# Latent attention: 32-column strips for the weighting, masks on the diagonal blocks only, one bank each for scores and transposed scores

### What does this kernel compute?

```python
def attention(x, W_dq, W_uq, W_dkv, W_uk, W_uv, W_o):     # x: 8, 256, 128
    k_eff = (W_dq.T @ W_uq.T @ W_uk).reshape(nh, hs, n_kvl)          # nh 16, hs 8, n_kvl 64
    v_eff = jnp.transpose((W_uv.T @ W_o.T).reshape(n_kvl, nh, hs), (1, 0, 2))
    c_kv = x @ W_dkv.T
    q = (x @ W_dq.T @ W_uq.T).reshape(B, T, nh, hs)
    q_lat = jnp.einsum('bqhd,hdl->bhql', q, k_eff)
    attn = jnp.einsum('bhql,bkl->bhqk', q_lat, c_kv) / sqrt(hs)
    attn = jnp.where(causal[None, None], attn, -jnp.inf)
    attn = jax.nn.softmax(attn, axis=-1)
    y_lat = jnp.einsum('bhqk,bkl->bhql', attn, c_kv)
    return jnp.einsum('bhql,hld->bqhd', y_lat, v_eff).reshape(B, T, C)
```

### What does the change do?

The weighting is done once a group instead of once a unit: four heads' values, padded to 32 columns each by GpSimd, are multiplied onto four strips of 32 output partitions, first all four for the first 128 keys, then all four for the second. The masks are added on the first and third 128-column block only. The scores have one bank pair and the transposed scores another, instead of two pairs that alternate. The masks of the transposed scores are issued at the head of each unit. The products of a unit's two heads are issued in alternation. Four probability buffers replace two, and the copy of the sums, the turning back and the normalising move to other units.

```diff
+        values = s.sb("values", [P, 2, H, ROW])
...
-        prob = [s.sb(f"prob{k}", [P, 2, 3 * P]) for k in range(2)]
-        vpad = s.sb("vpad", [P, 2, H, P])
+        prob = [s.sb(f"prob{k}", [P, 2, 3 * P]) for k in range(4)]
...
-        ps_s = [s.psum(f"s{k}", [P, 2, CH]) for k in range(2)]
+        ps_s, ps_st = s.psum("s", [P, 2, CH]), s.psum("st", [P, 2, CH])
...
-        PEEL = 3
+        PEEL = 4
...
             nc.gpsimd.memset(zeros[:], 0.0).then_inc(zeros_set, 1)
-
+            nc.gpsimd.memset(values[:, :, :, HS + 1:], 0.0)
+            pool.wait_ge(started, 1)
+            pool.wait_ge(v_read, 4)
+            need, done = tools(pool)
+
+            def place(b):
+                need("pv_done", b * G)
+                done(nc.gpsimd.tensor_copy(values[:, :, :, 0:HS + 1], val[:, bass.ds(b * 2, 2), :, :]), "v_placed")
+
+            place(0)
+            with pool.Fori(1, B) as b:
+                place(b)
...
+            def diagonal(o):
+                return o[:, 0:3 * P].rearrange("p (c x) -> p c x", c=3)[:, 0:3:2, :]
+
             def scores(b, u):
                 g = u // 2
                 need("got_k", b * G + g + 1)
-                need("exp_done", b * U + u - 1)
-                for i in range(2):
-                    nc.tensor.matmul(ps_s[u % 2][:, i, 0:3 * P], identb[:], causal3[:], start=True, stop=False, skip_group_check=True)
-                for i in range(2):
-                    r = slice(ROW * (2 * (u % 2) + i), ROW * (2 * (u % 2) + i + 1))
-                    o = ps_s[u % 2][:, i, :]
+                need("max_ready", b * U + u)
+                heads = [(slice(ROW * (2 * (u % 2) + i), ROW * (2 * (u % 2) + i + 1)), ps_s[:, i, :]) for i in range(2)]
+                for r, o in heads:
+                    nc.tensor.matmul(diagonal(o), identb[:], diagonal(causal3), start=True, stop=False, skip_group_check=True)
+                for r, o in heads:
                     nc.tensor.matmul(o[:, 0:P], qp[g % 2][r, 0:P], kp[g % 2][r, 0:P], start=False, stop=False, skip_group_check=True)
+                for r, o in heads:
                     last = nc.tensor.matmul(o[:, P:3 * P], qp[g % 2][r, P:T], kp[g % 2][r, :], start=False, stop=True, skip_group_check=True)
                 done(last, "s_done")
...
+            def mask_T(b, u):
+                need("exp_done", b * U + u)
+                for i in range(2):
+                    nc.tensor.matmul(diagonal(ps_st[:, i, :]), identb[:], diagonal(causal3T), start=True, stop=False, skip_group_check=True)
+
             def scores_T(b, u):
                 g = u // 2
                 need("q2_ready", b * U + u + 1)
-                for i in range(2):
-                    nc.tensor.matmul(ps_s[u % 2][:, i, 0:3 * P], identb[:], causal3T[:], start=True, stop=False, skip_group_check=True)
-                for i in range(2):
-                    r = slice(ROW * (2 * (u % 2) + i), ROW * (2 * (u % 2) + i + 1))
-                    o = ps_s[u % 2][:, i, :]
+                heads = [(slice(ROW * (2 * (u % 2) + i), ROW * (2 * (u % 2) + i + 1)), ps_st[:, i, :]) for i in range(2)]
+                for r, o in heads:
                     nc.tensor.matmul(o[:, 0:T], kp[g % 2][r, 0:P], q2[u % 2][r, :], start=False, stop=False, skip_group_check=True)
+                for r, o in heads:
                     last = nc.tensor.matmul(o[:, T:T + P], kp[g % 2][r, P:T], q2[u % 2][r, P:T], start=False, stop=True, skip_group_check=True)
                 done(last, "st_done")
 
-            def weigh(b, u):
-
-                need("exp_done", b * U + u + 1)
-                if u == 0:
-                    need("v_ready", b + 1)
-                if u % 2 == 0:
-                    need("sum_copied", b * G + u // 2)
-                for i in range(2):
-                    h = 2 * u + i
-                    first, final = h % GH == 0, h % GH == GH - 1
-                    nc.tensor.matmul(ps_o[:, 0:T], vpad[:, 0, h, :], prob[u % 2][:, i, 0:T], start=first, stop=False, skip_group_check=True)
-                    last = nc.tensor.matmul(ps_o[:, P:T], vpad[:, 1, h, :], prob[u % 2][:, i, T:T + P], start=False, stop=final, skip_group_check=True)
+            def weigh(b, g):
+
+                need("exp_done", b * U + 2 * g + 2)
+                need("sum_copied", b * G + g)
+                heads = [(ps_o[ROW * a:ROW * a + ROW], GH * g + a, prob[(2 * g + a // 2) % 4][:, a % 2, :]) for a in range(GH)]
+                if g == 0:
+                    need("v_placed", b + 1)
+                for o, h, p in heads:
+                    nc.tensor.matmul(o[:, 0:T], values[:, 0, h, :], p[:, 0:T], start=True, stop=False, skip_group_check=True)
+                for o, h, p in heads:
+                    last = nc.tensor.matmul(o[:, P:T], values[:, 1, h, :], p[:, T:T + P], start=False, stop=True, skip_group_check=True)
                 done(last, "pv_done")
...
             def unit(b, u, first=False, last_batch=False):
+                mask_T(b, u)
                 add_max(b, u)
                 if u + 1 < U:
...
                     rep(b, u // 2 + 1)
                 elif u % 2 == 0 and not last_batch:
                     rep(b + 1, 0)
-                if u % 2 and u >= 3:
-                    turn_back(b, (u - 3) // 2)
-                elif u == 1 and not first:
-                    turn_back(b - 1, G - 1)
-                if u:
-                    weigh(b, u - 1)
-                elif not first:
-                    weigh(b - 1, U - 1)
+                if u % 2:
+                    if u >= 3:
+                        weigh(b, (u - 3) // 2)
+                    elif not first:
+                        weigh(b - 1, G - 1)
+                else:
+                    if u >= 4:
+                        turn_back(b, u // 2 - 2)
+                    elif not first:
+                        turn_back(b - 1, G - 2 + u // 2)
 
             rep(0, 0)
             scores(0, 0)
             walk(pe, unit)
-            weigh(B - 1, U - 1)
+            turn_back(B - 1, G - 2)
+            weigh(B - 1, G - 1)
...
                 need("st_done", n + 1)
-                need("pv_done", n - 1)
-                done(nc.scalar.activation(prob[u % 2][:], ps_s[u % 2][:, :, 0:3 * P], ACT.Exp, scale=SC), "exp_done")
+                need("pv_done", b * G + u // 2 - 1)
+                done(nc.scalar.activation(prob[u % 4][:], ps_st[:, :, 0:3 * P], ACT.Exp, scale=SC), "exp_done")
...
-            nc.vector.memset(vpad[:], 0.0)
...
-                done(nc.vector.tensor_reduce(neg[u % 2][:, 0, :], ps_s[u % 2][:, :, 0:P], AX_X, ALU.max, negate=True), "neg_done")
-                done(nc.vector.tensor_reduce(neg[u % 2][:, 1, :], ps_s[u % 2][:, :, P:3 * P], AX_X, ALU.max, negate=True), "neg_done")
+                done(nc.vector.tensor_reduce(neg[u % 2][:, 0, :], ps_s[:, :, 0:P], AX_X, ALU.max, negate=True), "neg_done")
+                done(nc.vector.tensor_reduce(neg[u % 2][:, 1, :], ps_s[:, :, P:3 * P], AX_X, ALU.max, negate=True), "neg_done")
...
-            def place_values(b):
-                need("pv_done", b * U)
-                for a in range(GH):
-                    to = vpad[:].rearrange("p t (g a) c -> p t g a c", a=GH)[:, :, :, a, ROW * a:ROW * a + HS + 1]
-                    of = val[:, bass.ds(b * 2, 2), :, :].rearrange("p t (g a) e -> p t g a e", a=GH)[:, :, :, a, :]
-                    last = nc.vector.tensor_copy(to, of)
-                done(last, "v_ready")
-
             def copy_sums(b, g):
-                need("pv_done", b * U + 2 * g + 2)
+                need("pv_done", b * G + g + 1)
                 need("back_done", b * G + g)
...
             def unit(b, u, first=False, last_batch=False):
                 maximum(b, u)
-                if u == 1:
-                    if not first:
-                        copy_sums(b - 1, G - 1)
-                    place_values(b)
-                elif u % 2:
-                    copy_sums(b, (u - 3) // 2)
-                elif u >= 4:
-                    normalise(b, (u - 4) // 2)
-                elif not first:
-                    normalise(b - 1, G - 2 + u // 2)
+                if u % 2:
+                    if u >= 5:
+                        normalise(b, (u - 5) // 2)
+                    elif not first:
+                        normalise(b - 1, G - 2 + (u - 1) // 2)
+                else:
+                    if u >= 4:
+                        copy_sums(b, u // 2 - 2)
+                    elif not first:
+                        copy_sums(b - 1, G - 2 + u // 2)
 
             walk(dve, unit)
+            copy_sums(B - 1, G - 2)
             normalise(B - 1, G - 2)
             copy_sums(B - 1, G - 1)
             normalise(B - 1, G - 1)
```

(22 more changed lines are left out.)

### What did one profiled run look like?

How to read it: one execution, slowest core, us unless ns; L and a number is a source line. 1 busy time by engine, 2 the same in 40 slices (tenths; PEclk the granted TensorE clock), 3 DMA queues, 4 the chain that set the end, 5 groups by cost and what they waited for, 6 DMA issues and landing times. The chain is left out here.

```text
span 1117.4 us, 20696 instructions
## 1 busy us (share of the span) xinstructions
PE 826.8 (74%) x6848; PEld 641.8 (57%) x6849; DVE 581.9 (52%) x1379; ACT 419.4 (38%) x1162; POOL 285.5 (26%) x294
## 2 busy tenths in 40 slices
PE   1204768569997988979997655389999999952970
PEld 1202445348776767767786644247777777742970
DVE  4696454245553554534587664634555555570431
ACT  1002422145644553535455453233444444420430
POOL 0006537750110110111167774000000000005444
PEclk9556779879998999989999797589999999965895
DMA  2922315756666675675655431330000000001112
GB/s 55 397 115 71 118 59 145 188 180 197 181 176 217 201 199 167 193 230 153 172 142 147 126 91 35 124 136 1 0 0 0 0 0 0 1 3 55 48 50 73
DMA packets 87603, 124.14 MB, mean 111 GB/s; under 512 B 17752, under 2 KB 61408, under 8 KB 85984
## 3 DMA queue, kind: packets, MB, share of 16 engines
q1 hardware_dynamic: 68544, 95.29, 28.2%
q0 software_dynamic: 7168, 14.69, 4.5%
q10 hardware_dynamic: 11808, 13.11, 4.1%
HBM read 72.45 MB, written 50.59 MB: 110 GB/s over the span
## 5 line engine op out<-in xcount | busy, mean ns | idle before, releaser
L964 ACT ACTIVATE attn_sm<-attn_sm,attn_neg 128x128 f32<-128x128 f32 x256 | 99.5, 391 | 49.3 <-DVE attn_neg L1038 47.3
L347 POOL DMA_INDIRECT xs<-ln_xn,l_row x96 | 95.0, 990 | 53.9 <-issue 28.8
L1007 POOL TENSOR_TENSOR attn_sm<-attn_sm,attn_rc 128x512 f32<-128x512 f32 x34 | 35.3, 1039 | 285.7 <-DVE attn_rc L1042 285.7
L995 POOL DMA_INDIRECT ln_xn<-ys,l_row x96 | 93.8, 977 | 29.1 <-issue 22.7
L1496 POOL DMA_INDIRECT xs<-all_xn,all_slot x16 | 15.8, 989 | 290.8 <-DVE all_xn L1546 286.2
L1333 ACT ACTIVATE mla_prob<-mla_ps_s 128x768 f32<-128x768 f32 x64 | 51.9, 811 | 78.1 <-PE mla_ps_s L1253 78.1
L1266 PE MATMUL mla_ps_o<-mla_prob,mla_vpad 128*128 128x256 f32 x256 | 77.5, 385 | 0.0
L867 PE MATMUL attn_ps_a<-attn_we,attn_xT 128*128 128x128 f32 x320 | 48.1, 298 | 24.7 <-DMA attn_we<-in_picked 22.1
L1036 DVE TENSOR_TENSOR attn_sm<-attn_ps_s,l_masks 128x512 f32<-128x512 f32 x64 | 43.8, 684 | 35.5 <-PE attn_ps_s L893 35.5
L867 PEld LDWEIGHTS attn_ps_a<-attn_we,attn_xT 128*128 128x128 f32 x320 | 42.5, 205 | 32.6 <-issue 27.0
L1374 DVE TENSOR_REDUCE mla_neg<-mla_ps_s 128x2 f32<-128x256 f32 x64 | 27.2, 424 | 60.3 <-PE mla_ps_s L1235 59.7
(11 more groups left out here) (323 smaller groups left out, 2020.7 us busy)
## 6 DMA issues: line engine op xcount, KB each, us to landing
attn_we<-in_picked SPq DMA_DIRECT2D x160, 128.0 KB, 2.5
vrows<-attn_vb SPq DMA_DIRECT2D x64, 192.0 KB, 4.5
attn_v2s<-vrows SPq DMA_DIRECT2D x16, 768.0 KB
xs<-route_zeros SPq DMA_DIRECT2D x10, 1024.0 KB, 15.6
ys<-attn_yg SPq DMA_DIRECT2D x40, 256.0 KB, 3.1
attn_xg<-xs ACTq DMA_DIRECT2D x38, 256.0 KB, 3.2
all_pack<-in_pack SPq DMA_DIRECT2D x1, 4120.0 KB
attn_v2l<-vloc SPq DMA_DIRECT2D x32, 128.0 KB
```

The source lines that it names most:

```text
L347: pool.indirect_dma_start(out=xs, out_offset=bass.IndirectOffsetOnAxis(ap=row[:, q:q + 1], axis=0), in_=xn[:, q // PICKS, :], in_offset=No ...
L964: last = nc.scalar.activation(sm[n % 4][:, j, :], sm[n % 4][:, j, :], ACT.Exp, bias=neg[n % 4][:, j:j + 1], accum_out=tot[n % 4][:, j:j + 1])
L995: pool.indirect_dma_start(out=back[:, q % NT, :], out_offset=None, in_=ys, in_offset=bass.IndirectOffsetOnAxis(ap=row[:, n * K + k:n * K + ...
```

### How long did it take before?

| What | us |
|---|---|
| median of three runs | 1118.08 |
| the profiled execution's own time / its span | 1119.22 / 1117.4 |
| first and last start of the last product of a unit's transposed scores (L1253), 64 units | 750.9 and 978.7 |
| TensorE, ScalarE, VectorE busy between 860.00 and 980.00 (120.00 us) | 119.54, 50.52, 64.77 |

### What did the forecast say?

The loop was taken as bound by TensorE at 3.62 us a unit, then by latency at a mean of about 2.72. 64 x (3.62 - 2.72) = 58 us off 1118 gave 1060 us, range 1042 to 1084.

### What happened to the run time?

Run time went down by 4.8%.

The changed kernel took 1064.39 us, the median of four runs (1060.54 to 1066.53), beside 1117.68 us for the kernel before in the same job: a ratio of 0.952, 95% interval 0.949 to 0.956. That is 53.3 us less. Almost all of it came out of the loop over the units. The exponential of each unit tells the pace in the view of one tile, whose columns are the shortest, median and longest duration in ns and the first and last start in us.

The account below looks back on a forecast made before the run.

Parts of the forecast that it names:

- Strips side by side run at once: In the weighting, four overlapping strips take a group of four heads from 2.44 to about 0.7 us, 0.87 saved a unit.
- A ring through VectorE: Scores, reductions, small writes, the maximum's addition and next scores with masks: 1.43 + 0.16 + 0.26 + 0.75 = 2.6 us.
- The reason for the ring: With one bank for the scores, scores, reductions, small writes, addition and next scores form a ring of 2.6 us.
- The second ring, through the exponential: One transposed-score bank: addition 0.26, scores 0.75, transposed scores 0.38, exponential 0.811, waits 0.11, masks 0.22; 2.53 us.
- ScalarE's copies in every second unit: In even units two copies (0.369 and 0.484 us) follow the exponential, holding the next scores back some 0.3 us.
- TensorE's work: TensorE's work falls to about 2.5 us a unit, 2.4 if the paired strips of the scores overlap more.
- The masks' third block: Diagonal masks drop a third of 1536 columns, 0.2 us of TensorE's work.
- The way to the other side: Strips do not overlap; one-bank rings add 0.3 us of waits to 3.4: 3.7 us a unit, 1123 us; slower 0.02.

### Why was the prediction right, and where it was not?

**The main cause.** The loop was bound by TensorE (busy for 119.54 of 120 us, 3.61 us for a unit of two heads), and weighting the four heads of a group at once onto four strips of 32 output columns took work off it. With the weighting alone put back to full width the changed kernel takes 1107.24 us instead of 1064.39: 42.9 of the 53.3 us hang on the strips. They bring it only at the high clock, and in this kernel that hangs on where the masks of the transposed scores stand: with these alone put back between the two blocks of scores, TensorE's granted clock stays at 0.50 for the whole loop and the kernel takes 1168.35 us, slower than the kernel before (1116.51 beside it).

**Strips side by side run at once: right, a little too short.** The prediction took the doubling seen with 64-column halves in the first attention and gave a group's weighting 0.7 us instead of 2.44. It took 0.80 us from its start (779.31) to the next product (780.11), at the full clock, in a kernel that differs from the one before by the strips and what they need, and by 64 dense products (the burst) after its fourth unit. The Trainium skill, TensorEngine Tiling (Array Packing), Key Properties, says that different tiles can load weights and multiply in parallel; the trace agrees, with 232 records of 391 ns in 18.5 us.

**A ring through VectorE then sets the pace: right.** 2.6 us were predicted from reductions and small writes (1.43), waits, addition and the next scores with masks, 2.72 with ScalarE's share; the pace is 2.75 us a unit over the whole loop and 2.71 from 775 us on. A ring of 2.70 us can be read from one first reduction to the next, and in every unit between 780 and 900 us TensorE adds the maxima 0.05 to 0.06 us behind VectorE's last write. With the first reduction done twice, 0.34 us more of VectorE's work, a unit at the full clock took 0.30 us more and the kernel 21.4 us.

**The reason for the ring: wrong.** The prediction laid it on the scores having one pair of banks instead of two. The next scores stand behind the addition of the maxima in TensorE's order in both kernels, so they wait for VectorE whatever the banks. In the kernel with the strips alone and the burst, which has two alternating bank pairs, TensorE still waited for the maxima in 24 of 33 units between 800 and 900 us. Before, this ring was hidden by TensorE's own work.

**The second ring, through the exponential: hidden, with little slack.** It was predicted at 2.53 us, next to the first. Its last link is the pair of masks at the head of a unit, for which the prediction put 0.22 us. In the changed kernel the addition follows the start of these masks by 0.28 to 0.60 us between 780 and 900 us (833.23 to 833.75 in the unit shown), and always right behind VectorE, so this ring is the shorter one by 0.06 us at least.

**ScalarE's copies in every second unit: there, but smaller.** 0.3 us were predicted for the wait of the next scores for ScalarE's copies of the next group's queries and keys. In the changed kernel the scores' masks followed the addition after 0.43 us (830.98 to 831.41) where the copies stood in front, and after 0.28 us where not (833.75 to 834.03): 0.15 us. With the strips alone and the burst, where the exponential comes later, TensorE waited up to 0.5 us for them.

**TensorE's work: mis-sized.** 2.4 to 2.5 us a unit were predicted. By the starts of its rows, without the waits for other engines, it is about 2.1 us in a unit with a weighting (0.28 for the addition, 0.32 for the masks, 0.52 for both score blocks, 0.80 for the weighting, 0.22 for the transposed masks) and 2.3 in the other, an estimate of 2.2. The missing piece is that both score blocks overlap, 0.52 us together in the one and 0.68 in the other where the prediction left 0.43 + 0.38: they use four different row strips, and no masks stand between them. The page TensorEngine Tiling (Array Packing) of the Trainium skill, Key Properties, says too that changing the tiling mode drains TensorE. The waits of the weight loads agree with that: behind each pair of full-width masks the load of the first 32-row product waited, 0.32 us behind masks of 384 columns, 0.21 us behind 256. Moving the masks away left one such change fewer between the blocks; what that is worth at the full clock no run shows, as the ring through VectorE set the pace.

**The masks' third block: about a third of its worth.** 0.2 us of TensorE's work were put down for it; with the masks back on all blocks a unit took 0.07 us more (2.82), and the kernel 1065.75 us, not to be told from 1064.39.

**The way to the other side: the wrong one.** The prediction feared strips that do not overlap. The real one is the clock, and the prediction has no term for it; that the changed kernel left the low clock was luck for the forecast. The strips alone, with only what they need beside the kernel before, took 1195.75 us at a clock of 0.50, 4.85 us a unit. With a single burst of 7.85 us after the fourth unit the same kernel took 1097.25 us, at 1.00 and 3.05 us a unit.

The sum at the full clock, from 775 us on: 3.57 us a unit before, 3.05 with the strips alone, 2.71 with the rest; 0.52 and 0.34 us a unit, 33 and 21 us over 63 steps, 54 in all, beside 53.3 by the medians and 58 predicted. The rest was not taken apart further, but for the masks' third block (0.07 us a unit).

### What carries over to other kernels?

Small outputs of one TensorE stage belong side by side in 32-column strips, issued strip by strip, and products on different row strips should follow each other with no full-width product between, as here the clock hung on it. Once TensorE is no longer the limit, look for the ring through the other engines: it is set by the order of the instructions, and a doubled instruction measures it. And after each cut of TensorE's work look at the granted clock before judging it: a part of a good change that is tried alone can end at half the clock and look like a loss, and a few microseconds of dense products show whether that is all.

### What did the runs show of the hardware?

**The low clock can hold for as long as a loop lasts, though TensorE is in work nearly all the time.** With the strips alone the clock was 0.50 (1.2 GHz), with 68.97 of 70 us busy between 830 and 900, until the loop ended. The same loop kept 1.00 (2.4 GHz) for over 180 us once 64 full-width products back to back had raised it. So the level of a loop depends on how it was entered as well as on what it does. The Trainium skill, TensorE: Matmul & The Clock Gate, Part 1, describes throttling as the default state that activity releases. The burst agrees with that. The loop without it does not show such a release: it stayed at 0.50 for the 305 us from 745 to 1050 with TensorE busy by its records for 98% of them.

**Where a pair of masks stands decided it here.** The changed kernel rose from 0.61 between 752 and 760 us to 1.00; with the masks moved between the two score blocks, nothing else changed, it did not rise. The kernel before, with masks in that place but the weighting at full width, rose by 760 us as well, and the changed kernel with the weighting at full width, with the masks on all blocks and with one reduction doubled had risen by 770 us. Gaps in TensorE's work do not tell the two sorts apart: with the strips alone it was in work without a gap from 789 to 798 us and stayed at 0.50, while the changed kernel rose near 758 after a stretch without a gap from 752. Which property of the stream makes the difference, the overlap of the score blocks or the shorter unit, is open.

**Four heads in 32-column strips take about a third of their time at full width.** A group's 16 records took 0.80 us at the full clock, where two heads' eight at full width took 1.22 us, so 2.44 for four heads.
